# A second broadcast of B on TensorE, and the scan ahead of the next drive in units 0 to 2

## The chip, the cores and the metric

The kernel runs on the eight NeuronCores of one Trainium2 chip. Each core computes one of the eight batch elements of a decoder layer, with the same program and without talking to the others. The metric is device time in microseconds, of the slowest of the eight cores. A core has TensorE (PE: matmuls, with their weight loads as PEld), VectorE (DVE), ScalarE (ACT) and GpSimd (POOL) for arithmetic, and SyncE (SP), which here only issues DMAs. The engines run their own instruction lists in order and meet through semaphores.

## The reference, cut to what matters

The layer is a Mamba-style state-space block, then a cross attention and a router with a mixture of biases. The change touches the start of the scan of the first block.

```python
proj = hidden_states @ W_in.T                      # 112 tokens, 1024 -> 2 x 2048
x, gate = (proj[..., :D_IN], proj[..., D_IN:])
x = jax.nn.silu(causal_conv(x))                    # 4 taps
ssm = x @ W_x.T
ts, Bm, Cm = (ssm[..., :R], ssm[..., R:R + N], ssm[..., R + N:])   # R = 64, N = 16
ts, Bm, Cm = rms_forward(ts), rms_forward(Bm), rms_forward(Cm)
dt = jax.nn.softplus(ts @ W_dt.T + b_dt)
def step(state, inp):
    dA = jnp.exp(dt_t[..., None] * A)
    state = state * dA + (dt_t * u_t)[..., None] * B_t[:, None, :]
    y = jnp.einsum('bdn,bn->bd', state, C_t)
_, ys = jax.lax.scan(step, init, xs)
y = (ys + x * D) * jax.nn.silu(gate)
return y @ W_out.T
```

## The kernel before, in words

The 2048 channels lie as 16 tiles of 128 partitions; time (112 steps) is the free axis. The scan is cut into 32 **units**. A unit is one pair of channel tiles (`ST = 2`) and one group of four states (`NU = 4`): unit q works on pair q // 4 and group q % 4, so units 0 to 3 are the four groups of the first pair. For each unit

- ACT computes `decay` = exp(dt x A) in eight activations of 128x111 (L376, function `decays`), into one of two PSUM tensors `decay0` and `decay1`, each two banks wide. The first column of every row in them has to be zero; that is a memset (L702), done once for each tensor.
- DVE computes the **drive** u x B of 128x896 (L752, `drive`) into one of three buffers, and then the **scan** (L762, `scan`) over decay and drive, into one of four buffers `h`.
- POOL multiplies h by C (L283), and PE adds the products up and turns them into `y` (L444, `sum_states`). The scan of unit q waits for the sum of unit q - 4, because of the four buffers.

B and C have to stand in all 128 partitions: tensor `bc_all`, with 16 states x (B, C) x 112. It is filled in two ways. Group 0 comes by PE: four matmuls with a one-hot weight pick a row of `bc` and spread it over all partitions (L499, `broadcast`), into PSUM tensor `y`; ACT copies it to `bc_all` (L363, `bc_copy`). It is done for B (s = 0) and later for C (s = 1), and the second waits until the first is copied. Groups 1 to 3 come by DMA: SP stores `bc` in DRAM (L237) and reads it back three times with a partition broadcast, 448 KB each (L241), signalled by `bc_in[0]` to `bc_in[2]` (`bc_in1` to `bc_in3` in the instruction lists).

Ahead of this stands a short chain: the conv of the last x tile (L695), `ssm` (L704), its square `ssm_sq` (L706), the mean by one matmul of PE (L584), the inverse root on ACT (L329, L331), `ts` and `bc` on DVE (L708, L709), `dt_tiles(0)` on PE (L489), softplus on ACT (L335, L339, L345), `step_sizes` (L715) and `drive_inputs` (L725, u = dt x x) on DVE. The step sizes come in five parts; part 0 is the two tiles of the first pair, part 1 the next two. PE fills its time with the gate projection, 16 tiles of eight matmuls (L461, tile `shared`), each after a weight tile of 512 KB that SP loads into 11 slots (L226). A matmul on float32 is two rows in the trace. All orders are written out by hand; none is set by a scheduler.

DVE's order at the start is: `step_sizes(0)`, `drive_inputs(0)`, `drive(0)`, then for each q the loop body, where the next drive stands ahead of the scan, with `drive(1)` behind `scan(0)` as the exception:

```python
            for q in range(UNITS):
                if 0 < q < UNITS - 1:
                    drive(q + 1)
                ...                      # step_sizes, drive_inputs, silu_gate, gated, where due
                scan(q)
                if q == 0:
                    drive(1)
```

Of the kernel before, what the change touches and what calls it, by code (L numbers as in the profile page):

```python
# [17 lines left out]
L, H = 112, 1024  # L18
DI, NS, R, KC = 2048, 16, 64, 4
SK, E = 375, 64  # L20
P = 128
NI, NK = DI // P, H // P
HALF = H // 2
SSM = R + 2 * NS
# [6 lines left out]
ST = 2  # L31
NU = 4
SUBS = NI // ST
UPS = NS // NU
# [47 lines left out]
def decoder_layer(nc, x, ctx, ctx_t, w_in, w_out, w_x, w_dt, consts, means, w_router, b_router, e_bias, out):  # L82
    bc_rows = nc.dram_tensor("bc_rows", (NS, 2 * L), F32, kind="Internal").ap()
    with ExitStack() as stack:
        def sb(name, shape):
            return stack.enter_context(nc.sbuf_tensor(name, shape, F32))
# [4 lines left out]
        def sem(name):  # L91
            return stack.enter_context(nc.semaphore(name))
# [17 lines left out]
        ts = sb("ts", [R + 1, L])  # L110
        bc = sb("bc", [SSM, L])
        bc_all = sb("bc_all", [P, NS, 2, L])
        soft = sb("soft", [P, 3, W])
        gate = sb("gate", [P, 3, W])
        sg = sb("sg", [P, NI, L])
# [65 lines left out]
        xd_ready = sem("xd_ready")  # L181
        ssm_full, ssm_copied, sq_ready, mean_full = sem("ssm_full"), sem("ssm_copied"), sem("sq_ready"), sem("mean_full")
        ms_log, ms_rs, ts_ready, bc_ready = sem("ms_log"), sem("ms_rs"), sem("ts_ready"), sem("bc_ready")
        bc_full, bc_copied, bc_stored = sem("bc_full"), sem("bc_copied"), sem("bc_stored")
        bc_in = [sem(f"bc_in{c}") for c in range(1, UPS)]
        z_full, z_abs, z_exp, z_log = sem("z_full"), sem("z_abs"), sem("z_exp"), sem("z_log")
# [104 lines left out]
        def _(act):  # L291
# [96 lines left out]
            soft_exp(0)  # L388
            soft_log(0)
            bc_copy(0)  # L390
            act.wait_ge(decay_zero, 2)
            act.wait_ge(a_ready, 1)
            decays(0, range(NU * ST))
            bc_copy(1)
            for q in range(UNITS):
                if q < UNITS - 1:
                    decays(q + 1, range(NU * ST))
                if q % UPS == 1 and q >= UPS:
                    y_rows(q // UPS - 1)
                if q in SOFT_ACT:  # L400
                    soft_abs(SOFT_ACT[q])
                    soft_exp(SOFT_ACT[q])
                if q in LOG_ACT:
                    soft_log(LOG_ACT[q])
                if q in GATE_ACT:
                    gate_exp(GATE_ACT[q])
                    gate_log(GATE_ACT[q])
                    gate_sigmoid(GATE_ACT[q])
# [32 lines left out]
        def _(pe):  # L441
# [48 lines left out]
                                     start=True, stop=True)  # L490
                last.then_inc(z_full, 1)

            def broadcast(s):

                if s:
                    pe.wait_ge(bc_copied, s)
                for n in range(NU):
                    pick = ident[R:SSM, R + 2 * n + s:R + 2 * n + s + 1].to_broadcast([2 * NS, P])
                    last = pe.matmul(YB[:, n * L:(n + 1) * L], lhsT=pick, rhs=bc[R:SSM, :],  # L499
                                     start=True, stop=True)  # L500
                last.then_inc(bc_full, 1)

            def sum_states(q):

# [72 lines left out]
            gate_tile(0, range(0, 5))  # L577
            for i in range(NI - 3, NI):
                ssm_tile(i)
            gate_tile(0, range(5, 8))  # L580
            gate_tile(1, range(0, 2))
            pe.wait_ge(mean_in, 16)
            pe.wait_ge(sq_ready, 1)
            pe.matmul(M[0][0:SSM, 0:L], lhsT=mean_w[:, :], rhs=ssm_sq[:, :], start=True, stop=True).then_inc(mean_full, 1)  # L584
            gate_tile(1, range(2, 7))
            pe.wait_ge(wdt_in, 16)
            pe.wait_ge(ones_ready, 2)
            pe.wait_ge(ts_ready, 1)
            dt_tiles(0)
            pe.wait_ge(bc_ready, 1)  # L590
            broadcast(0)
            gate_tile(1, range(7, 8))
            gate_tile(2, range(0, 6))
            broadcast(1)
            gate_tile(2, range(6, 8))
            for q in range(UNITS):
                if q in DT_PE:
                    dt_tiles(DT_PE[q])
# [67 lines left out]
        def _(dve):  # L666
# [31 lines left out]


            dve.wait_ge(conv_step, (KC - 1) * NI)  # L700
            for s in range(DECAYS):
                dve.memset(decay[s][:, :, :, 0:1].rearrange("p n i t -> p (n i) t"), 0.0).then_inc(decay_zero, 1)  # L702
            dve.wait_ge(ssm_full, 1)
            dve.tensor_copy(ssm[:, :], YB[0:SSM, 0:L]).then_inc(ssm_copied, 1)  # L704
            dve.wait_ge(ssm_copied, 1)
# [34 lines left out]
            def drive(q):  # L740

                sub, n0 = q // UPS, NU * (q % UPS)
                p = dt_part(ST * sub)
                dve.wait_ge(u_ready, p + 1)
                if q == 0:
                    dve.wait_ge(bc_copied, 1)
                elif q < UPS:
                    dve.wait_ge(bc_in[q - 1], 16)
                if q >= DRIVES:
                    dve.wait_ge(scan_done, q - DRIVES + 1)  # L750
                i0 = ST * (sub % 2)
                dve.tensor_tensor(drv[:, q % DRIVES, :, :, :],  # L752
                                  u[:, i0:i0 + ST, :].unsqueeze(1).to_broadcast([P, NU, ST, L]),
                                  bc_all[:, n0:n0 + NU, 0, :].unsqueeze(2).to_broadcast([P, NU, ST, L]),
                                  ALU.mult).then_inc(drive_done, 1)

            def scan(q):
# [9 lines left out]
            step_sizes(0)  # L767
            drive_inputs(0)
            drive(0)
            for q in range(UNITS):  # L770
                if q in DRIVE_DVE and DRIVE_DVE[q] != 1:
                    drive_inputs(DRIVE_DVE[q])
                if 0 < q < UNITS - 1:
                    drive(q + 1)
                if q in STEP_DVE:
                    step_sizes(STEP_DVE[q])
# [4 lines left out]
                if q % UPS == 2 and q >= UPS:  # L781
                    gated(q // UPS - 1)
                scan(q)
                if q == 0:
                    drive(1)
                if q == UNITS - 1:

                    dve.wait_ge(scan_done, UNITS)
# [109 lines left out]
```

## Time and profile before

| | us |
|---|---|
| median of 3 runs | 194.31 (193.77, 194.31, 196.42) |
| profiled execution, its own time | 192.76 |
| its span on the slowest core (core 4) | 191.0 |
| its spans on the eight cores | 185.9 to 191.0 |

A span goes from a core's first to its last instruction; the time holds 1.76 us more than the longest span. The profile is taken on core 4 unless a core is named. "Busy" leaves out waiting and issuing. The granted clock is the share of its full clock (2.4 GHz) that TensorE had.

### The profile page before, as it was taken

To read this page: it belongs to the slowest core of one execution; us is meant where nothing else is said; L and a number is where in the kernel's file an instruction comes from. 1 tells how busy PE (TensorE), PEld (TensorE's weight loads), DVE (VectorE), ACT (ScalarE), POOL (GpSimd) and SP (SyncE) were. 2 spreads that over 40 slices of the span, in tenths; PEclk is the share of its full clock that TensorE was granted. 3 is DMA by queue.
4 is the path that set the end of the run, shared out by engine and by line. 5 is a ranking of instruction groups with operands and counts; after the bars stand their busy time and mean duration, and the time that the engine had idled before them with its cause. 6 is when DMAs were issued, how large, how long until landed. Compare 5 with 4: busy or idle time off the path is not lost.

```text
span 191.0 us, 3044 instructions; the slowest of 8 cores (185.9 to 191.0 us)
## 1 busy us (share of the span) xinstructions
PE 165.3 (87%) x1081; PEld 136.1 (71%) x1081; DVE 138.2 (72%) x188; ACT 115.8 (61%) x361; POOL 77.1 (40%) x51
## 2 busy tenths in 40 slices
PE   6399999999967899998797727999989879999983
PEld 6399999999866798897697613756537377457671
DVE  0615554453549999999998999999999993334564
ACT  2235322325796879789989697886696894022141
POOL 1000101011040858457574674866585772930000
PEclk9859999999996579999999995899999969999997
DMA  5999999992079999999998943367000000000003
GB/s 128 290 306 339 325 302 235 369 318 119 6 181 251 347 347 345 266 221 185 227 222 275 297 183 126 116 189 221 37 0 0 0 0 0 5 0 0 0 0 96
DMA packets 9416, 32.82 MB, mean 172 GB/s; under 512 B 1298, under 2 KB 1650, under 8 KB 9209
## 3 DMA queue, kind: packets, MB, share of 16 engines
q1 hardware_dynamic: 8890, 32.08, 57.3%
q10 hardware_dynamic: 512, 0.56, 1.1%
q8 instruction: 8, 0.13, 0.3%
q14 instruction: 6, 0.05, 0.1%
HBM read 32.17 MB, written 0.47 MB: 171 GB/s over the span
## 4 chain that ended last, share of the span: by engine, by line
PE 48%; DVE 27%; DMA 9%; ACT 8%; issue 4%; POOL 1%; SPq 0%; DVEq 0%; ACTq 0%; POOLq 0%
PE decay L461 16%; DVE h L762 15%; PE y L444 9%; PE shared L534 8%; DVE drv L752 5%; PE shared L461 5%; ACT decay L376 5%; DMA bc_all<-bc_rows 4%; PE decay L630 3%; DMA rows<-x 3%; DMA bc_rows<-bc 1%; PE y L472 1%; PE y L643 1%; PE decay L444 1%; POOL h L283 1%
## 5 line engine op out<-in xcount | busy, mean ns | idle before, releaser
L283 POOL TENSOR_TENSOR h<-h,bc_all 128x896 f32<-128x896 f32 x31 | 65.6, 2116 | 46.6 <-DVE h L762 46.6
L376 ACT ACTIVATE decay<-dt,a_neg 128x111 f32<-128x111 f32 x256 | 73.4, 339 | 16.9 <-DVE h L762 16.7
L762 DVE TENSOR_TENSOR_SCAN h<-decay,drv 128x896 f32<-128x896 f32 x32 | 64.3, 2013 | 0.9 <-ACT decay L376 0.9
L444 PE MATMUL y<-ident,h 128*112 128x128 f32 x256 | 35.2, 289 | 7.1 <-POOL h L283 7.0
L444 PEld LDWEIGHTS y<-ident,h 128*112 128x112 f32 x256 | 30.7, 142 | 12.9 <-POOL h L283 11.0
L461 PE MATMUL shared<-xnT,wr 128*128 128x112 f32 x256 | 35.0, 294 | 1.4 <-DVE dt L715 1.4
L752 DVE TENSOR_TENSOR drv<-u,bc_all 128x896 f32<-128x896 f32 x32 | 34.3, 1071 | 2.4 <-DMA bc_all<-bc_rows 2.2
L461 PEld LDWEIGHTS shared<-xnT,wr 128*128 128x128 f32 x256 | 33.3, 209 | 1.8 <-DVE dt L715 1.6
L461 PE MATMUL decay<-xnT,wr 128*128 128x112 f32 x256 | 32.5, 288 | 0.0
L534 PE MATMUL shared<-wr,v 128*112 128x512 f32 x64 | 31.9, 623 | 0.0
L461 PEld LDWEIGHTS decay<-xnT,wr 128*128 128x128 f32 x256 | 31.8, 205 | 0.0
L695 DVE SCALAR_TENSOR_TENSOR xs<-decay,cst,xs 128x111 f32<-128x111 f32 (+2 forms) x48 | 15.9, 332 | 17.8 <-ACT xs L321 16.6
L321 ACT ACTIVATE xs<-decay,cst 128x112 f32<-128x112 f32 x16 | 7.1, 443 | 21.9 <-PE decay L461 21.9
L268 POOL TENSOR_TENSOR xd<-xs,cst 128x448 f32<-128x448 f32 x4 | 3.7, 932 | 40.9 <-ACT xs L317 40.9
L534 PEld LDWEIGHTS shared<-wr,v 128*112 128x112 f32 x64 | 10.8, 188 | 8.7 <-issue 8.7
L302 ACT COPY xnT<-decay 128x448 f32<-128x448 f32 (+1 forms) x4 | 1.9, 486 | 12.5 <-PE decay L444 12.5
L444 PE MATMUL y<-ident,y_t 112*128 112x112 f32 x16 | 3.4, 294 | 6.3 <-ACT y_t L385 6.3
L444 PEld LDWEIGHTS y<-ident,y_t 112*128 112x128 f32 x16 | 1.9, 149 | 9.6 <-ACT y_t L385 9.0
L288 POOL TENSOR_TENSOR kT<-kT,kmean_all 128x375 f32<-128x375 f32 x8 | 7.0, 911 | 3.4 <-ACT kmean_all L418 3.4
L669 DVE BATCH_NORM_STATS2 stats<-rows 112x6 f32<-112x512 f32 (+1 forms) x8 | 4.3, 556 | 4.8 <-DMA rows<-x 4.6
L560 PE MATMUL y<-ident 128*128 128x128 f32 x30 | 5.2, 343 | 1.6 <-POOL ident L261 1.6
L736 DVE TENSOR_TENSOR v<-y,sg 128x224 f32<-128x224 f32 x8 | 3.1, 385 | 4.6 <-PE y L444 4.6
(118 smaller groups left out, 132.4 us busy)
## 6 DMA issues: line engine op xcount, KB each, us to landing
wr<-w_in SPq DMA_DIRECT2D x32, 512.0 KB, 16.0
wr<-w_out SPq DMA_DIRECT2D x16, 512.0 KB, 15.8
kv<-ctx SPq DMA_DIRECT2D x1, 1500.0 KB
kT<-ctx_t SPq DMA_DIRECT2D x1, 1500.0 KB, 35.4
bc_all<-bc_rows SPq DMA_DIRECT2D x3, 448.0 KB, 6.6
wx<-w_x SPq DMA_DIRECT2D x1, 768.0 KB, 14.9
wdt<-w_dt SPq DMA_DIRECT2D x1, 520.0 KB
rw<-w_router SPq DMA_DIRECT2D x1, 256.0 KB, 11.5
```

The costliest lines, as they stand in the source:

```text
L283: pool.tensor_tensor(hc, hc, c_n, ALU.mult).then_inc(hc_done, 1)
L288: pool.tensor_tensor(kT[:, k, :], kT[:, k, :], kmean_all[:, :], ALU.add).then_inc(kT_centred, 1)
L321: act.activation(xs[:, i, :], XB[i % 4][:, 0:L], ACT.Identity, bias=cb[:, i:i + 1], scale=cw[:, i, KC - 1:KC]).then_inc(conv_started, 1)
L376: ins = act.activation(decay[q % DECAYS][:, n, i, 1:L], dt[:, tile, 1:L], ACT.Exp, scale=a_neg[:, tile, n0 + n:n0 + n + 1])
L444: return pe.matmul(o, lhsT=i, rhs=ident[0:k, 0:k], start=start, stop=stop, is_transpose=True)
L461: last = pe.matmul(o, lhsT=w[:, k * P:(k + 1) * P], rhs=xnT[:, k, :], start=(k == 0), stop=(k == NK - 1))
L534: last = pe.matmul(OUT[k][0:L, :], lhsT=v[:, t, :], rhs=w[:, k * HALF:(k + 1) * HALF], start=(t == 0), stop=(t == NI - 1))
L560: pe.matmul(o[:, 0:P], lhsT=ident[:, :], rhs=ident[:, :], start=True, stop=True)
L630: last = pe.matmul(SCORE[0:L, 0:SK], lhsT=xnT[:, k, :], rhs=kT[:, k, :], start=(k == 0), stop=(k == NK - 1))
L695: dve.scalar_tensor_tensor(xs[:, i, back:L], XB[i % 4][:, 0:L - back], cw[:, i, KC - 1 - back:KC - back], xs[:, i, back:L], ALU.mult, ALU. ...
L752: dve.tensor_tensor(drv[:, q % DRIVES, :, :, :], u[:, i0:i0 + ST, :].unsqueeze(1).to_broadcast([P, NU, ST, L]), bc_all[:, n0:n0 + NU, 0, : ...
L762: dve.tensor_tensor_scan(h[:, q % STATES, :, :, :].rearrange("p n i t -> p (n i t)"), D[q % DECAYS][:, 0:NU * ST * L], drv[:, q % DRIVES, ...
```

## The change

Four edits that belong together:

- PE computes the broadcast of B of group 1 as well, into the first bank of `decay1`, right behind the one of group 0. DVE copies it to a new SBUF tensor `b1` and only then zeroes the first columns of `decay1` (`restart(1)`), which had stood early. ACT waits for that memset before the decays of unit 1. `drive(1)` reads `b1` in the place of what the DMA brings. The DMA stays, since C of group 1 and the later pairs use it.
- In the loop of DVE the scan of units 0 to 2 stands ahead of the drive of the next unit (`UPS - 1` is 3).
- On PE the mean matmul moves ahead of four gate matmuls.
- On PE five gate matmuls stand between the broadcasts of B and of C, in place of seven, and `gate_tile(2)` is done in one piece behind C.

```diff
@@ scalar
             bc_copy(0)
-            act.wait_ge(decay_zero, 2)
+            act.wait_ge(decay_zero, 1)
             act.wait_ge(a_ready, 1)
             decays(0, range(NU * ST))
             bc_copy(1)
+            act.wait_ge(decay_zero, 2)
@@ tensor
-            gate_tile(0, range(5, 8))
-            gate_tile(1, range(0, 2))
+            gate_tile(0, range(5, 6))
             pe.wait_ge(mean_in, 16)
             pe.wait_ge(sq_ready, 1)
             pe.matmul(M[0][0:SSM, 0:L], lhsT=mean_w[:, :], rhs=ssm_sq[:, :], start=True, stop=True).then_inc(mean_full, 1)
-            gate_tile(1, range(2, 7))
+            gate_tile(0, range(6, 8))
+            gate_tile(1, range(0, 3))
...
             dt_tiles(0)
             pe.wait_ge(bc_ready, 1)
-            broadcast(0)
-            gate_tile(1, range(7, 8))
-            gate_tile(2, range(0, 6))
-            broadcast(1)
-            gate_tile(2, range(6, 8))
+            broadcast(0, 0, YB).then_inc(bc_full, 1)
+            broadcast(0, NU, DA[1]).then_inc(b1_full, 1)
+            gate_tile(1, range(3, 8))
+            pe.wait_ge(bc_copied, 1)
+            broadcast(1, 0, YB).then_inc(bc_full, 1)
+            gate_tile(2)
@@ vector, drive(q)
                 if q == 0:
                     dve.wait_ge(bc_copied, 1)
+                elif q == 1:
+                    dve.wait_ge(b1_copied, 1)
                 elif q < UPS:
                     dve.wait_ge(bc_in[q - 1], 16)
...
+                b_n = b1[:, :, :] if q == 1 else bc_all[:, n0:n0 + NU, 0, :]
@@ vector
             drive(0)
+            dve.wait_ge(b1_full, 1)
+            dve.tensor_copy(b1[:, :, :].rearrange("p n t -> p (n t)"), DA[1][:, 0:NU * L]).then_inc(b1_copied, 1)
+            dve.wait_ge(b1_copied, 1)
+            restart(1)
             for q in range(UNITS):
...
-                if 0 < q < UNITS - 1:
+                if UPS - 1 <= q < UNITS - 1:
                     drive(q + 1)
...
                 scan(q)
-                if q == 0:
-                    drive(1)
+                if q < UPS - 1:
+                    drive(q + 1)
```

TensorE's list around the mean matmul (L584), before. `shared1` is the bank that takes the gate, `x3` means three in a row:

```order
L472 MATMUL y<-xs,wx 96x112 [waits x_silu] x3
L461 MATMUL shared1<-xnT,wr 128x112 x3
L461 MATMUL shared1<-xnT,wr 128x112 [waits w_in6]
L461 MATMUL shared1<-xnT,wr 128x112
L584 MATMUL shared0<-ssm_sq,mean_w 96x112 [waits sq_ready,mean_in]
L461 MATMUL shared1<-xnT,wr 128x112 x5
```

And after:

```order
L475 MATMUL y<-xs,wx 96x112 [waits x_silu] x3
L464 MATMUL shared1<-xnT,wr 128x112
L584 MATMUL shared0<-ssm_sq,mean_w 96x112 [waits sq_ready,mean_in]
L464 MATMUL shared1<-xnT,wr 128x112 x2
L464 MATMUL shared1<-xnT,wr 128x112 [waits w_in6]
L464 MATMUL shared1<-xnT,wr 128x112 x2
```

One gate matmul stands between the last of `ssm` and the mean, where five stood; behind it there are five as before.

TensorE's list from the broadcasts on, before:

```order
L499 MATMUL y<-bc,ident 128x112 [waits bc_ready]
L499 MATMUL y<-bc,ident 128x112 x3
L461 MATMUL shared1<-xnT,wr 128x112
L461 MATMUL shared1<-xnT,wr 128x112 [waits w_in7]
L461 MATMUL shared1<-xnT,wr 128x112 x5
L499 MATMUL y<-bc,ident 128x112 [waits bc_copied]
L499 MATMUL y<-bc,ident 128x112 x3
```

And after:

```order
L500 MATMUL y<-bc,ident 128x112 [waits bc_ready]
L500 MATMUL y<-bc,ident 128x112 x3
L500 MATMUL decay1<-bc,ident 128x112 x4
L464 MATMUL shared1<-xnT,wr 128x112 x5
L500 MATMUL y<-bc,ident 128x112 [waits bc_copied]
L500 MATMUL y<-bc,ident 128x112 x3
L464 MATMUL shared1<-xnT,wr 128x112 [waits w_in7]
L464 MATMUL shared1<-xnT,wr 128x112 x7
```

Four matmuls into `decay1` came in, two gate matmuls went behind the broadcast of C.

VectorE's list from `drive(0)` to the scan of unit 2, before (`bc_in1` is the landing of group 1):

```order
L752 TENSOR_TENSOR drv<-u,bc_all 128x896 [waits bc_copied,u_ready]
L762 SCALAR_TENSOR_TENSOR h<-decay0,drv 128x896 [waits drive_done,decay_ready]
L752 TENSOR_TENSOR drv<-u,bc_all 128x896 [waits bc_in1,u_ready]
L752 TENSOR_TENSOR drv<-u,bc_all 128x896 [waits bc_in2,u_ready]
L715 SCALAR_TENSOR_TENSOR dt<-shared0,soft 128x224 [waits z_log]
L725 TENSOR_TENSOR u<-dt,xs 128x224 [waits dt_ready]
L762 SCALAR_TENSOR_TENSOR h<-decay1,drv 128x896 [waits drive_done,decay_ready]
L752 TENSOR_TENSOR drv<-u,bc_all 128x896 [waits scan_done,bc_in3,u_ready]
L762 SCALAR_TENSOR_TENSOR h<-decay0,drv 128x896 [waits drive_done,decay_ready]
```

And after:

```order
L761 TENSOR_TENSOR drv<-u,bc_all 128x896 [waits bc_copied,u_ready]
L780 COPY b1<-decay1 128x448 [waits b1_full]
L706 MEMSET decay1 128x8 [waits b1_copied]
L771 SCALAR_TENSOR_TENSOR h<-decay0,drv 128x896 [waits drive_done,decay_ready]
L761 TENSOR_TENSOR drv<-u,b1 128x896 [waits b1_copied,u_ready]
L721 SCALAR_TENSOR_TENSOR dt<-shared0,soft 128x224 [waits z_log]
L731 TENSOR_TENSOR u<-dt,xs 128x224 [waits dt_ready]
L771 SCALAR_TENSOR_TENSOR h<-decay1,drv 128x896 [waits drive_done,decay_ready]
L761 TENSOR_TENSOR drv<-u,bc_all 128x896 [waits bc_in2,u_ready]
L771 SCALAR_TENSOR_TENSOR h<-decay0,drv 128x896 [waits drive_done,decay_ready]
L761 TENSOR_TENSOR drv<-u,bc_all 128x896 [waits scan_done,bc_in3,u_ready]
```

The copy and the memset came in ahead of the scan of unit 0. The drive of unit 2, which waits for `bc_in2`, went from ahead of the step sizes of part 1 to behind the scan of unit 1.

## Rows read from the trace of the kernel before

**Rows 1.** The page: the span, DVE and PEclk in 40 slices of 4.8 us.

```profile
span 191.0 us, 3044 instructions; the slowest of 8 cores (185.9 to 191.0 us)
...
DVE  0615554453549999999998999999999993334564
...
PEclk9859999999996579999999995899999969999997
```

**Rows 2.** Spans and granted clocks of three of the eight cores.

```profile
core 1: 187.9 us, clock 0.959
...
core 4: 191.0 us, clock 0.923
...
core 7: 187.4 us, clock 0.950
```

**Rows 3.** The chain of work that ended last, core 4: start, us, what.

```profile
48.31 2.85 DMA bc_rows<-bc
...
52.03 8.52 DMA bc_all<-bc_rows
```

**Rows 4.** DVE in order of time, core 4: start, duration, [idle before it, ended by].

```profile
46.00 0.31 DVE L706 TENSOR_TENSOR ssm_sq<-ssm 96x112 f32<-96x112 f32 x1
...
48.01 0.27 DVE L709 TENSOR_TENSOR bc<-ssm,ssm_rs 32x112 f32<-32x112 f32 x1
...
50.49 0.40 DVE L725 TENSOR_TENSOR u<-dt,xs 128x224 f32<-128x224 f32 x1
50.93 1.09 DVE L752 TENSOR_TENSOR drv<-u,bc_all 128x896 f32<-128x896 f32 x1
52.91 2.02 DVE L762 TENSOR_TENSOR_SCAN h<-decay,drv 128x896 f32<-128x896 f32 x1 [0.89 <-ACT decay L376]
57.15 2.19 DVE L752 TENSOR_TENSOR drv<-u,bc_all 128x896 f32<-128x896 f32 x2 [2.22 <-DMA bc_all<-bc_rows]
59.26 0.38 DVE L715 SCALAR_TENSOR_TENSOR dt<-shared,soft 128x224 f32<-128x224 f32 x1
...
59.98 2.02 DVE L762 TENSOR_TENSOR_SCAN h<-decay,drv 128x896 f32<-128x896 f32 x1
...
65.81 0.62 DVE L730 TENSOR_TENSOR sg<-shared,gate 128x448 f32<-128x448 f32 x1
66.34 2.02 DVE L762 TENSOR_TENSOR_SCAN h<-decay,drv 128x896 f32<-128x896 f32 x1
```

**Rows 5.** ACT in order of time, core 4.

```profile
50.58 2.30 ACT L376 ACTIVATE decay<-dt,a_neg 128x111 f32<-128x111 f32 x8
52.81 0.52 ACT L363 COPY bc_all<-y 128x448 f32<-128x448 f32 x1
...
56.26 0.39 ACT L345 ACTIVATE soft<-soft 128x224 f32<-128x224 f32 x1
```

**Rows 6.** PE in order of time, core 4.

```profile
46.61 0.36 PE L584 MATMUL shared<-ssm_sq,mean_w 96*96 96x112 f32 x2
...
48.73 1.14 PE L499 MATMUL y<-bc,ident 32*128 32x112 f32 x8
49.80 1.81 PE L461 MATMUL shared<-xnT,wr 128*128 128x112 f32 x14
51.54 1.14 PE L499 MATMUL y<-bc,ident 32*128 32x112 f32 x8
...
59.70 3.75 PE L461 MATMUL shared<-xnT,wr 128*128 128x112 f32 x16 [1.38 <-DVE dt L715]
```

**Rows 7.** The same two steps of part 1 on core 1.

```profile
58.51 0.38 DVE L715 SCALAR_TENSOR_TENSOR dt<-shared,soft 128x224 f32<-128x224 f32 x1
...
56.81 0.39 ACT L345 ACTIVATE soft<-soft 128x224 f32<-128x224 f32 x1
```

**Rows 8.** And on core 7.

```profile
57.98 0.38 DVE L715 SCALAR_TENSOR_TENSOR dt<-shared,soft 128x224 f32<-128x224 f32 x1
...
54.34 0.39 ACT L345 ACTIVATE soft<-soft 128x224 f32<-128x224 f32 x1
```

**Rows 9.** A stretch, core 4: busy time (instructions) of each engine, granted clock, DMA.

```profile
45.00:53.00 8.00, 7.73 (x61) 7.16 (x62) 3.09 (x8) 6.08 (x17) 0.93 (x1) 1.00 0.03 8
```

**Rows 10.** PE in order of time, core 4: sixteen sums, twice.

```profile
131.05 1.91 PE L444 MATMUL y<-ident,h 128*112 128x128 f32 x16
...
154.59 3.55 PE L444 MATMUL y<-ident,h 128*112 128x128 f32 x16
```

More of the change, by code:

```diff
@@ L112, in decoder_layer @@
         bc_all = sb("bc_all", [P, NS, 2, L])
+        b1 = sb("b1", [P, NU, L])
         soft = sb("soft", [P, 3, W])
@@ L183, in decoder_layer @@
         ms_log, ms_rs, ts_ready, bc_ready = sem("ms_log"), sem("ms_rs"), sem("ts_ready"), sem("bc_ready")
+        b1_full, b1_copied = sem("b1_full"), sem("b1_copied")
         bc_full, bc_copied, bc_stored = sem("bc_full"), sem("bc_copied"), sem("bc_stored")
@@ L491, in dt_tiles, with broadcast @@
                 last.then_inc(z_full, 1)
-            def broadcast(s):
-                if s:
-                    pe.wait_ge(bc_copied, s)
+            def broadcast(s, first, o):
                 for n in range(NU):
[L498 to L501, printed above, removed]
+                    row = R + 2 * (first + n) + s
+                    last = pe.matmul(o[:, n * L:(n + 1) * L], lhsT=ident[R:SSM, row:row + 1].to_broadcast([2 * NS, P]),
+                                     rhs=bc[R:SSM, :], start=True, stop=True)
+                return last
             def sum_states(q):
@@ L700, in _, with restart @@
             dve.wait_ge(conv_step, (KC - 1) * NI)
-            for s in range(DECAYS):
+            def restart(s):
                 dve.memset(decay[s][:, :, :, 0:1].rearrange("p n i t -> p (n i) t"), 0.0).then_inc(decay_zero, 1)
+            restart(0)
             dve.wait_ge(ssm_full, 1)
@@ L751, in drive @@
                 i0 = ST * (sub % 2)
+                b_n = b1[:, :, :] if q == 1 else bc_all[:, n0:n0 + NU, 0, :]
                 dve.tensor_tensor(drv[:, q % DRIVES, :, :, :],
                                   u[:, i0:i0 + ST, :].unsqueeze(1).to_broadcast([P, NU, ST, L]),
-                                  bc_all[:, n0:n0 + NU, 0, :].unsqueeze(2).to_broadcast([P, NU, ST, L]),
+                                  b_n.unsqueeze(2).to_broadcast([P, NU, ST, L]),
                                   ALU.mult).then_inc(drive_done, 1)
```

## The prediction

> **What bounds the kernel now.** I read the page first [rows 1]: VectorE's line of 40 slices shows nines from the 13th slice (57 us) to the 33rd (about 154 us), with one 8 among them. In that stretch VectorE is the bound: whatever starts its run of scans earlier should move all that follows. In front of it the digits are 3, 5 and 4, so VectorE waits there, and the question is for what. The cores next: core 4 sets the time with 191.0 us, cores 1 and 7 end at 187.9 and 187.4, and none before 185.9 [rows 1, 2]. The chain of waits names the store and reload of B and C as part of what ended last: 2.85 us for the store and 8.52 for the last reload [rows 3]. The instruction list of VectorE then shows the hole itself: the scan of unit 0 ends at 54.93, the drive of unit 1 starts at 57.15, and 2.22 us of idle time end with the DMA [rows 4]. From there on VectorE runs without a gap: drives 1 and 2 to 59.34, the step sizes of part 1 at 59.26 (neighbours overlap by about 0.1 us in these rows), scan 1 at 59.98, scan 3 at 66.34. So VectorE is behind by a DMA that lands too late, and what decides the gain is what comes next once the drive of unit 1 no longer waits for it.
>
> **The sum, step by step, on core 4.**
>
> The mean matmul. `ssm_sq` is done at 46.31 and the matmul starts only at 46.61 [rows 4, 6], since five gate matmuls run ahead of it. With one ahead, it starts a wake-up after 46.31; I take 46.36, 0.25 us earlier. ACT, `ts`, `bc` and `dt_tiles(0)` follow it directly, and so does the scan of unit 0, which starts 0.03 us after the decays that end at 52.88 [rows 4, 5]. Scan 0 then starts at 52.66 and ends at 54.68. Gain so far 0.25 us.
>
> The copy of `b1` and the memset, ahead of scan 0. Drive 0 ends at 52.02 before, 51.77 after [rows 4]. No row shows a copy of 448 columns by VectorE. Bounds: not under 0.27 us, what a 112-column operation takes, nor over 0.62, the 448-column product with one operand in PSUM [both rows 4]. I take 0.62, the row of equal width. It then ends at 52.43, and a memset of eight columns behind a wait adds about 0.1 us: 52.53, ahead of the 52.66 at which the decays release the scan anyway. Nothing on the path at this price, with 0.13 us to spare; a copy 0.3 us dearer would cost 0.17. Its input is there: broadcast 0 would start 0.3 us earlier than 48.73 and takes 1.07 us to the next row [rows 6], the second one is done by about 50.6.
>
> By the Trainium skill (VectorE: DVE Perf Modes, the section on the TRN2 errata) an operation out of PSUM takes 120 cycles plus its columns at 0.96 GHz, so (120 + 448) / 960 = 0.59 us, an estimate; by it the spare time is 0.16 us.
>
> The broadcasts and ACT. PE now has, from broadcast 0 at about 48.43, eight passes of it, eight of the one for `b1`, ten gate passes (five matmuls) and broadcast 1. Before, it had eight, fourteen, eight. Eight broadcast passes take 1.07 us (48.73 to 49.80), fourteen gate passes 1.74 (49.80 to 51.54), so 0.124 each [rows 6]: 48.43 + 1.07 + 1.07 + 1.24 = 51.81, and 1.14 more is 52.95, where it ended at 52.68 before. ACT copies C at 52.81 [rows 5], which it had been free to do right behind the decays; now the decays end at 52.63 but C is there only at 52.95, so the copy starts at about 53.0, 0.19 us later than before. The decays of unit 1 and the softplus of part 1 follow on ACT without a gap, so the last log of part 1 ends at 56.65 + 0.19 = 56.84. `dt_tiles(1)` on PE, behind two extra gate matmuls and the new broadcast, is done by about 55.1, and ACT asks for it at 55.65: covered, with 0.5 us. The new wait of ACT for the memset is over at 52.53, ahead of 53.4 when it asks.
>
> The drive of unit 1. It needs `b1` (52.4) and no DMA: it starts at scan 0's end, 54.6, and is done by 55.7.
>
> What is late next: the step sizes of part 1 stand ahead of scan 1 on VectorE and wait for that log. They start at 56.86, where they stood at 59.26. But drive 2, done before them in the old order, is still owed: 0.98 us from start to start of the next. It also stands right ahead of its own scan now. From `u` to drive 0, a dependent pair, the next starts 0.04 us after the end (50.89 to 50.93), an independent one 0.1 before it [rows 4], so 0.14 is lost once. The gain on core 4 is 59.26 - 56.86 - 0.98 - 0.14 = **1.28 us**; scan 3, at 66.34 before, should start near 65.06.
>
> The other two landings. The drives of units 1 and 2 ran as one piece from 57.15, so group 2 was there by 58.25; drive 2 now asks at 59.5. Group 3 landed by 52.03 + 8.52 = 60.55 [rows 3], drive 3 asks at 62.5. Both are hidden, with 1.3 us and 2 us. POOL's product of unit 0 needs the copy of C, at 53.5, and the scan, at 54.7: no change. Its product of unit 1 needs group 1, at 57.15, and scan 1, at 59.6.
>
> What rides along at no cost. Gate tiles 1 to 3 free their weight slots up to 1.5 us later, so SP issues up to four weight loads later; they queue behind six others that are in flight, and no wait of PE for a weight shows anywhere behind 45 us. The sum of unit 0 on PE came after a wait for POOL; gate tile 3 now ends near 56.9, as POOL does. The bank of decay 1 is free, since the conv is over.
>
> **The other cores.** With the same four terms a core gains (start of its step sizes of part 1) - (end of its log) - 1.33 us. Core 1: 58.51 - 57.20 - 1.33 = -0.02 [rows 7]. Core 7: 57.98 - 54.73 - 1.33 = 1.92 [rows 8]. Those are the ends; the gain is as large as the DMA was late on that core. Cores 1 and 7 stand at 187.9 and 187.4 [rows 2], so core 4 stays the last, at 189.7 us.
>
> From there to the end VectorE carries the shift and the tail is a chain behind its last scan. The profiled execution would go from 192.76 to 191.5 us. It is 1.55 below the median of the runs shown, and the same 1.3 off that gives **193.0 us**, a gain of 0.7%. A measurement of this kernel can tell about 2% from no change.
>
> **The rivals.**
>
> *Nothing reaches the clock on the wall.* The slowest core of an execution need not be one on which the reload was late. On core 1 the gain is nil, and a landing one microsecond earlier on core 4 takes 1.0 of its 1.28 us. For it: the idle time before drive 1 is a matter of how the DMAs of eight cores fall. Against it: core 4 is the slowest partly because of it. Time 194.1.
>
> *TensorE's clock stays up.* After the wait at 59.70 sixteen passes take 3.75 us [rows 6]; the clock line is at 6, 5 and 7 there and at 6 in the tail [rows 1], and the sums at 154.59 take 3.55 where others take 1.91 [rows 10]. In the new order PE has no wait before about 60. The fall behind 58 us is off the path, since the buffers of h give four units of slack; only the one in the tail is on it, worth 3.55 - 1.91 = 1.64. If the shift moves it out of the way: 193.0 - 1.6 = 191.4. Against it: nothing in the change touches the waits that stand before them.
>
> *TensorE's clock falls at the start: slower than before.* PE now has one gate matmul, 0.26 us of work, and then waits for `ssm_sq` from about 45.75 to 46.31. The stretch from 45 to 53 us has clock 1.00 [rows 9], PE being busy for 7.73 of its 8 us. At the lower of the two clocks a gate pass takes 3.75 / 16 = 0.234 us against 0.129, 0.105 more. From the mean to the end of broadcast 1 there are 10 + 4 + 8 + 8 + 10 + 8 = 48 passes: 5.0 us. The copy of C then starts at 58.0, the log ends at 61.9, and with 1.12 for drive 2 that is 3.8 us later than now: 198.1. It turns into a loss from some 12 slow passes on. The wait is too short for me to give it much.
>
> The Trainium skill (TensorE: Matmul & The Clock Gate, Part 1) says that "the default state is throttled, and activity releases the throttle"; it speaks against taking work away from ahead of a wait, and would make this the case if the activity lost here counted.
>
> *The change does not do what it says.* If group 2 lands more than 1.3 us later than now, drive 2 is the one that waits, with its scan right behind. Core 4's reload of group 3 took 8.52 us; a group 2 that took as long would land at 60.1, and cost 0.6: 193.6.
>
> **How the numbers follow.** Chances: the forecast 0.52, nothing 0.22, clock up 0.13, clock down at the start 0.07, a late group 2 0.06. The forecast's own range is 191.7 to 194.3: a core gain between 0 and 1.92, the copy's bounds inside it, and 0.6 us for the clock waits of the middle. To hold 8 in 10 the range takes in nothing (up to 195.2, since the three runs shown differ by 2.6 us) and part of clock up: 190.8 to 195.2. Faster by over 2% (under 190.4): half of clock up, with more than the tail restored, 0.07. Slower by over 2% (over 198.2): most of clock down, 0.05. Within 2%: 0.88.
>
> **What the new profile would show.** The mean matmul 0.05 us behind `ssm_sq`; the copy of `b1` at about 0.6 us, and scan 0 still released by the decays; drive 1 straight behind scan 0; an idle time of about 1.2 us on VectorE ahead of the step sizes of part 1, ended by the log on ACT, on every core and of the same length; no VectorE wait on a DMA of `bc_all`. The distance from `bc` to scan 3, 18.33 us on core 4 now, should fall to 17.3 (with the 0.25 ahead of `bc` on top). I am wrong if scan 0 is released by the memset or the copy, if the log of part 1 ends more than 0.5 us later than it did, if drive 2 or 3 waits for its DMA, or if the shift at scan 3 is gone at the last scan.

## The result, and the profile after

The changed kernel takes **194.96 us** (median of 14 runs, 193.71 to 196.76), the kernel before 193.61 in the same runs. The ratio is **1.0091**, 95% interval 1.0053 to 1.0128: slower by 0.9%, where I forecast 0.7% faster. It lies in the stated range, but on the wrong side. The ratios, here and below, compare only fast runs, those in which neither die of four cores lagged behind the other at a lower clock, so they are not the quotients of the medians; the profiled executions of the changed kernel, e1 and e7 were slow ones.

Spans and clocks of the cores in the profiled execution (194.21 us), to be read beside [rows 2]:

```profile
core 0: 186.6 us, clock 0.961
core 1: 191.9 us, clock 0.926
core 2: 187.3 us, clock 0.967
core 3: 186.3 us, clock 0.957
core 4: 192.3 us, clock 0.934
core 5: 185.9 us, clock 0.968
core 6: 191.7 us, clock 0.933
core 7: 187.4 us, clock 0.941
```

Two kinds of cores: 1, 4 and 6 near 192, the others near 187. VectorE in order of time on one of each kind, core 0 first; it answers to [rows 4].

```profile
46.84 0.27 DVE L715 TENSOR_TENSOR bc<-ssm,ssm_rs 32x112 f32<-32x112 f32 x1
...
50.76 0.61 DVE L780 COPY b<-decay 128x448 f32<-128x448 f32 x1
51.45 0.07 DVE L706 MEMSET decay<- 128x8 f32 x1
51.73 2.02 DVE L771 TENSOR_TENSOR_SCAN h<-decay,drv 128x896 f32<-128x896 f32 x1 [0.21 <-ACT decay L378]
53.67 1.06 DVE L761 TENSOR_TENSOR drv<-u,b 128x896 f32<-128x896 f32 x1
55.87 0.39 DVE L721 SCALAR_TENSOR_TENSOR dt<-shared,soft 128x224 f32<-128x224 f32 x1 [1.14 <-ACT soft L347]
...
58.54 1.06 DVE L761 TENSOR_TENSOR drv<-u,bc_all 128x896 f32<-128x896 f32 x1
59.71 2.02 DVE L771 TENSOR_TENSOR_SCAN h<-decay,drv 128x896 f32<-128x896 f32 x1
...
64.16 2.01 DVE L771 TENSOR_TENSOR_SCAN h<-decay,drv 128x896 f32<-128x896 f32 x1
```

Core 4:

```profile
45.20 0.31 DVE L712 TENSOR_TENSOR ssm_sq<-ssm 96x112 f32<-96x112 f32 x1
...
47.11 0.27 DVE L715 TENSOR_TENSOR bc<-ssm,ssm_rs 32x112 f32<-32x112 f32 x1
...
59.09 0.39 DVE L721 SCALAR_TENSOR_TENSOR dt<-shared,soft 128x224 f32<-128x224 f32 x1 [4.06 <-ACT soft L347]
...
67.38 2.02 DVE L771 TENSOR_TENSOR_SCAN h<-decay,drv 128x896 f32<-128x896 f32 x1
```

Both lost the wait for the DMA and both have one for the log of part 1. It is 1.14 us on core 0 and 4.06 on core 4. From `bc` to scan 3 it is 64.16 - 46.84 = 17.32 us on core 0, and 67.38 - 47.11 = 20.27 on core 4. What differs is on PE, core 0 and then core 4:

```profile
48.53 1.05 PE L500 MATMUL decay<-bc,ident 32*128 32x112 f32 x8
49.52 1.37 PE L464 MATMUL shared<-xnT,wr 128*128 128x112 f32 x10
50.81 1.14 PE L500 MATMUL y<-bc,ident 32*128 32x112 f32 x8
51.88 2.04 PE L464 MATMUL shared<-xnT,wr 128*128 128x112 f32 x16
53.76 0.61 PE L492 MATMUL shared<-ts,wdt 65*128 65x112 f32 x4
```

```profile
45.66 0.40 PE L584 MATMUL shared<-ssm_sq,mean_w 96*96 96x112 f32 x2 [0.57 <-DVE ssm_sq L712]
...
47.83 1.14 PE L500 MATMUL y<-bc,ident 32*128 32x112 f32 x8
48.81 1.05 PE L500 MATMUL decay<-bc,ident 32*128 32x112 f32 x8
49.79 1.66 PE L464 MATMUL shared<-xnT,wr 128*128 128x112 f32 x10
51.38 2.04 PE L500 MATMUL y<-bc,ident 32*128 32x112 f32 x8
53.35 3.75 PE L464 MATMUL shared<-xnT,wr 128*128 128x112 f32 x16
56.90 0.92 PE L492 MATMUL shared<-ts,wdt 65*128 65x112 f32 x4
```

The same instructions, at the same pace up to 49.8 us; then sixteen gate passes take 3.75 us where core 0 takes 2.04. The stretch from 50 to 57 us has a granted clock of 0.55 on core 4 and 1.00 on core 0. In the next two lines, core 4 first, the numbers with brackets are the busy times of PE, PEld, DVE, ACT and POOL, and the number right behind them is the clock:

```profile
50.00:57.00 7.00, 7.00 (x35) 6.61 (x35) 4.70 (x5) 4.73 (x17) 2.09 (x1) 0.55 0.67 161
```

```profile
50.00:57.00 7.00, 7.00 (x62) 6.79 (x62) 5.54 (x8) 6.64 (x24) 2.09 (x1) 1.00 0.76 198
```

PE is busy for all 7 us in both; on core 4 the clock goes to the lower of its two levels and PE does 35 matmul passes in place of 62. `dt_tiles(1)` (L492) is the last of them on the path: it ends at 57.8 on core 4, and the log follows late. I call that a **fall**: a clock below full that begins within 6 us behind `bc`. In all runs of this study the falls begin 2.6 to 5.9 us behind `bc`, and the next stretch at a lower clock begins no earlier than 9.6. The last `v` of VectorE (L742, `y` times the gate), where the tail begins, comes 158.73 - 46.84 = 111.9 us behind `bc` on core 0 and 164.37 - 47.11 = 117.3 on core 4, so the 2.95 us at scan 3 have become 5.4:

```profile
158.73 0.39 DVE L742 TENSOR_TENSOR v<-y,sg 128x224 f32<-128x224 f32 x1 [2.48 <-PE y L447]
```

```profile
164.37 0.39 DVE L742 TENSOR_TENSOR v<-y,sg 128x224 f32<-128x224 f32 x1 [3.75 <-PE y L447]
```

1.27 of that is the longer wait shown here, and about 1.2 came between. These 2.4 us need no fall. Core 7 did not fall, and has them as well:

```profile
45.24 0.27 DVE L715 TENSOR_TENSOR bc<-ssm,ssm_rs 32x112 f32<-32x112 f32 x1
...
62.56 2.02 DVE L771 TENSOR_TENSOR_SCAN h<-decay,drv 128x896 f32<-128x896 f32 x1
...
159.45 0.39 DVE L742 TENSOR_TENSOR v<-y,sg 128x224 f32<-128x224 f32 x1 [3.74 <-PE y L447]
```

Its scan 3 is on time, 17.32 us behind `bc`. From scan 3 to the last v it takes 96.9 us, core 4 takes 97.0 and core 0 takes 94.6. The kernel before has both lengths too: 163.04 - 66.34 = 96.7 us on core 4, where the last v waits 3.72 us, and 160.00 - 65.59 = 94.4 on core 1, where it waits 2.48.

What a fall itself costs is read at the step sizes and at scan 3.

### The profile page after: what moved, and what is told of

It is laid out like the page before. It is cut to its first block, busy times and chain, and to the rows that moved or that the text cites. A ratio compares the mean times of both kernels' runs of the same rounds, so it can differ in the third digit from the quotient of the medians.

```text
span 192.3 us, 3062 instructions; the slowest of 8 cores (185.9 to 192.3 us)
## 1 busy us (share of the span) xinstructions
PE 167.6 (87%) x1089; PEld 136.7 (71%) x1089; DVE 138.7 (72%) x189; ACT 116.1 (60%) x361; POOL 77.2 (40%) x51
## 4 chain that ended last, share of the span: by engine, by line
PE 37%; DVE 31%; DMA 16%; ACT 7%; issue 7%; SPq 0%; DVEq 0%; ACTq 0%
DVE h L771 18%; DMA wr<-w_in 16%; PE shared L535 8%; PE y L447 8%; DVE drv L761 7%; PE decay L464 5%; PE shared L464 5%; ACT decay L378 4%; PE decay L632 3%; PE y L500 2%; PE y L645 1%; PE decay L447 1%; DVE v L742 1%; DVE res L869 1%; PE decay L656 1%
## 5 line engine op out<-in xcount | busy, mean ns | idle before, releaser
L447 PE MATMUL y<-ident,h 128*112 128x128 f32 x256 | 36.2, 294 | 6.3 <-POOL h L285 6.2
L447 PEld LDWEIGHTS y<-ident,h 128*112 128x112 f32 x256 | 31.6, 144 | 11.9 <-POOL h L285 10.0
L464 PE MATMUL shared<-xnT,wr 128*128 128x112 f32 x256 | 34.2, 289 | 0.0
L761 DVE TENSOR_TENSOR drv<-u,bc_all 128x896 f32<-128x896 f32 x31 | 33.2, 1073 | 0.1
L464 PE MATMUL decay<-xnT,wr 128*128 128x112 f32 x256 | 30.7, 276 | 2.5 <-DMA wr<-w_in 2.5
L464 PEld LDWEIGHTS shared<-xnT,wr 128*128 128x128 f32 x256 | 32.6, 205 | 0.3 <-issue 0.2
L464 PEld LDWEIGHTS decay<-xnT,wr 128*128 128x128 f32 x256 | 29.4, 192 | 3.2 <-DVE xs L697 2.4
L561 PE MATMUL y<-ident 128*128 128x128 f32 x30 | 6.0, 379 | 1.6 <-POOL ident L263 1.6
L721 DVE SCALAR_TENSOR_TENSOR dt<-shared,soft 128x448 f32<-128x448 f32 (+1 forms) x5 | 2.7, 530 | 6.4 <-ACT soft L347 6.4
L561 PEld LDWEIGHTS y<-ident 128*128 128x128 f32 x30 | 5.5, 284 | 1.6 <-POOL ident L263 1.6
```

Of the source, the lines that this page charges most:

```text
L447: return pe.matmul(o, lhsT=i, rhs=ident[0:k, 0:k], start=start, stop=stop, is_transpose=True)
L464: last = pe.matmul(o, lhsT=w[:, k * P:(k + 1) * P], rhs=xnT[:, k, :], start=(k == 0), stop=(k == NK - 1))
L561: pe.matmul(o[:, 0:P], lhsT=ident[:, :], rhs=ident[:, :], start=True, stop=True)
L761: dve.tensor_tensor(drv[:, q % DRIVES, :, :, :], u[:, i0:i0 + ST, :].unsqueeze(1).to_broadcast([P, NU, ST, L]), b_n.unsqueeze(2).to_broadc ...
```

## The experiments

Fourteen runs, each beside the kernel before on the same chip. "Fell" counts the cores of the profiled execution that fell within 6 us behind `bc`; "log" is the distance from `bc` to the step sizes of part 1 on the cores that did not (given for the versions that have the second broadcast). The kernel before, unaltered: 0 of 8.

| run | ratio (95%) | fell | log, us |
|---|---|---|---|
| changed kernel | 1.0091 (1.0053 to 1.0128) | 3 of 8 | 9.03 |
| e12, again | 1.0093 (1.0039 to 1.0146) | 5 of 8 | 9.03 |
| e1, mean matmul back | 0.9984 (0.9938 to 1.0031) | 4 of 8 | 9.03 |
| e2, wait filled | 1.0075 (1.0037 to 1.0114) | 4 of 8 | 9.03 |
| e3, broadcasts split | 1.0147 (1.0080 to 1.0215) | 6 of 8 | 9.38 |
| e4, mean matmul alone | 1.0040 (0.9998 to 1.0082) | 0 of 8 | - |
| e6, 8 more narrow passes | 0.9992 (0.9945 to 1.0038) | 2 of 8 | - |
| e7, 8 more full passes | 1.0029 (0.9990 to 1.0067) | 0 of 8 | - |
| e13, 16 more narrow | 1.0059 (0.9981 to 1.0138) | 6 of 8 | - |
| e14, 16 more full | none (two runs) | 0 of 8 | - |
| e9, order of drives alone | 0.9970 (0.9921 to 1.0018) | 0 of 8 | - |
| e10, before, wide | 0.9994 (0.9959 to 1.0029) | 0 of 8 | - |
| e11, wide with zeros | 0.9982 (0.9941 to 1.0022) | 0 of 8 | 8.67 |
| e5, wide | 0.9946 (0.9910 to 0.9983) | 0 of 8 | 8.77 |
| e8, wide, C late | 0.9894 (0.9854 to 0.9935) | 0 of 8 | 8.34 |

**e1, the mean matmul put back.**

```diff
-            gate_tile(0, range(5, 6))
+            gate_tile(0, range(5, 8))
+            gate_tile(1, range(0, 2))
...
-            gate_tile(1, range(3, 8))
+            gate_tile(1, range(7, 8))
+            gate_tile(2, range(0, 4))
...
-            gate_tile(2)
+            gate_tile(2, range(4, 8))
```

> The changed kernel with one part undone: five gate matmuls stand ahead of the mean matmul again, as in the kernel before; the second broadcast, the copy and the order of drives stay. In the profile of the changed kernel the granted clock fell to 0.50 between 50 and 57 us on cores 1, 4 and 6, and there the step sizes of part 1 started 2.9 us later than on the others. Theory A, the wait of 0.57 us in front of the mean matmul takes TensorE's clock down a few microseconds later: with the wait gone no core falls there, the distance from bc to scan 3 is 17.3 to 17.5 us on all eight, and the time is 193.0, or 1% under the changed kernel. Theory B, sixteen broadcast passes in a row of 32 rows each do it: two or three cores fall as before and the time stays within 0.3% of the changed kernel, 195. Theory C, chance of these executions: no difference to either.

The time came out as theory A had it, but the profile does not bear theory A out: four cores fell without any wait there. Core 4 of this run:

```profile
48.06 1.05 PE L500 MATMUL decay<-bc,ident 32*128 32x112 f32 x8
49.04 1.57 PE L464 MATMUL shared<-xnT,wr 128*128 128x112 f32 x10
50.54 2.05 PE L500 MATMUL y<-bc,ident 32*128 32x112 f32 x8
```

Only eight gate passes stand between the broadcast of C and `dt_tiles(1)` here, not sixteen, so a fall costs 1.3 to 2.2 us at the step sizes, not 2.95. That makes 0.8 to 1.7 us; the run lies 1%, or 2 us, under the changed kernel, and what the rest is, no run shows. Judging by the time alone I would have kept a wrong cause.

**e2, the wait filled.**

```diff
             gate_tile(0, range(5, 6))
+            keep_warm(2, U)
```

> The changed kernel with its order kept and two matmuls of 128x128 (four passes, 0.48 us, results not used) put into the wait ahead of the mean matmul. Theory A, the wait takes the clock down: no core falls at 50 us, time 193.0 to 193.3, since the mean matmul is at most 0.1 us later. Theory B, the sixteen broadcast passes: cores fall as in the changed kernel, 195.

The four passes took 0.62 us, and 0.12 us of the wait was left. Four cores fell, 1.0075. Theory A is out.

**e3, gate matmuls between the two broadcasts of B.**

```diff
             broadcast(0, 0, YB).then_inc(bc_full, 1)
+            gate_tile(1, range(3, 6))
             broadcast(0, NU, DA[1]).then_inc(b1_full, 1)
-            gate_tile(1, range(3, 8))
+            gate_tile(1, range(6, 8))
```

> The changed kernel with three gate matmuls (six passes, 0.75 us) between the broadcast of group 0 and the one of group 1, and two behind, instead of five behind; the wait ahead of the mean matmul stays. The copy of b1 then starts about 0.3 us later at most and still ends by the time the decays of unit 0 are done. Theory B, sixteen broadcast passes in a row: fewer or no cores fall, time 193.2. Theory A, the wait: two or three cores fall as in the changed kernel, 195.

Six fell, 1.0147, the slowest of all; more than either theory had expected. That the sixteen passes stand in a row is not what matters.

**e4, the mean matmul alone,** in the kernel before, with the gate matmuls around the mean matmul split as in the change.

```diff
-            gate_tile(0, range(5, 8))
-            gate_tile(1, range(0, 2))
+            gate_tile(0, range(5, 6))
...
-            gate_tile(1, range(2, 7))
+            gate_tile(0, range(6, 8))
+            gate_tile(1, range(0, 3))
...
-            gate_tile(1, range(7, 8))
-            gate_tile(2, range(0, 6))
+            gate_tile(1, range(3, 8))
+            gate_tile(2, range(0, 2))
...
-            gate_tile(2, range(6, 8))
+            gate_tile(2, range(2, 8))
```

> The kernel before with the mean matmul alone moved, one gate matmul ahead of it instead of five, and all else as before: no second broadcast, the order of drives of before. Theory A, the wait takes the clock down by itself: cores fall at 50 us, ACT gets C up to 1.5 us later, but the drive of unit 1 waits for its DMA anyway, so the time is 193.6 to 195. Theory B: no core falls there, the chain is 0.2 us shorter and the time is 193.4, the same as before.

No core fell. The ratio of 1.004 can't be told from 1.

**e5, wide broadcasts.** What was left was the third broadcast as such. A pass of it uses 32 rows of the array.

```diff
-            dve.tensor_tensor(bc[R:SSM, :], ssm[R:SSM, :], ssm_rs[R:SSM, 1, :], ALU.mult)
+            dve.tensor_tensor(bc[:, :], ssm[:, :], ssm_rs[:, 1, :], ALU.mult)
...
-                    last = pe.matmul(o[:, n * L:(n + 1) * L], lhsT=ident[R:SSM, row:row + 1].to_broadcast([2 * NS, P]),
-                                     rhs=bc[R:SSM, :], start=True, stop=True)
+                    last = pe.matmul(o[:, n * L:(n + 1) * L], lhsT=ident[0:SSM, row:row + 1].to_broadcast([SSM, P]),
+                                     rhs=bc[:, :], start=True, stop=True)
```

> The changed kernel, all orders kept; only the broadcasts contract over 96 partitions in place of 32: bc is computed for all 96 rows of ssm in the same one instruction, and the one-hot weight picks the same row. So far TensorE's clock fell between 2 and 5 us behind bc on 3 of 8 cores of the changed kernel, on 4 of 8 with the mean matmul put back, 4 of 8 with the wait filled, 6 of 8 with the broadcasts split, and on none of the kernel before, nor with the mean matmul moved alone. That speaks against the wait, and for 24 broadcast passes (8 more than before) within 5 us. Theory B2, passes that use 32 of 128 rows count as little work for the clock: with 96 rows no core, or one, falls, distance bc to scan 3 is 17.3 us on all, time 192.8 to 193.3. Theory D, it is the number of passes or instructions and not their rows (or the reading of a broadcast weight): 3 to 5 cores fall, 195.

No core fell, and the changed kernel becomes 0.5% faster than the one before; its interval lies wholly under those of the changed kernel and of e12. Core 4:

```profile
47.95 1.06 PE L500 MATMUL y<-bc,ident 96*128 96x112 f32 x8
48.84 1.06 PE L500 MATMUL decay<-bc,ident 96*128 96x112 f32 x8
49.74 1.28 PE L464 MATMUL shared<-xnT,wr 128*128 128x112 f32 x10
50.85 1.06 PE L500 MATMUL y<-bc,ident 96*128 96x112 f32 x8
51.75 1.95 PE L464 MATMUL shared<-xnT,wr 128*128 128x112 f32 x16
```

**e6 and e7, narrow or full passes added to the kernel before.** Both go into columns of `decay1` that nothing reads.

```diff
             broadcast(0)
+            for _ in range(4):
+                pe.matmul(D[1][0:P, 896:896 + L], lhsT=ident[R:SSM, R:R + 1].to_broadcast([2 * NS, P]), rhs=bc[R:SSM, :], start=True, stop=True)
```

and for e7, in the same place:

```diff
+            for _ in range(4):
+                pe.matmul(D[1][0:L, 896:896 + L], lhsT=xnT[:, 1, :], rhs=xnT[:, 0, :], start=True, stop=True)
```

> The kernel before with four more broadcast matmuls (eight passes of 32 rows, 1.0 us) behind the broadcast of B, into unused columns of a bank; nobody reads them. Nothing else of the change is in it. Theory B2: two to six of eight cores fall between 2 and 6 us behind bc, and the time goes to 194.5 to 195.5, since C and the softplus of part 1 come 2 to 3 us late on those cores. Theory D or the change's other parts: no core falls, time 193.3 to 193.8.

> The same place, number of passes and columns as the run with four more broadcast matmuls, but each contracts over all 128 rows, with dense operands (two tiles of the turned input). Theory B2: no core falls, time 193.3 to 193.8. Theory D, the number of passes: as many cores fall as with the narrow ones.

Two of eight against none, and no difference in time: the direction, but too few to tell. The 194.49 us of e6 lie at the edge of the 194.5 to 195.5 expected with a fall, but the kernel before took 194.10 beside it, and the ratio is 0.9992. Hence the double dose.

**e13 and e14, the same with `range(8)`.**

> The kernel before with eight more broadcast matmuls (sixteen passes of 32 rows, 2 us) behind the broadcast of B, twice the dose of the run with four; nobody reads them. If narrow passes are what takes the clock down, at least five of eight cores fall between 1 and 7 us behind bc (two of eight with half the dose), and the time goes to 196 or more. If it was something else in the changed kernel and the two of eight were chance: none to two cores fall, 195.

> The same place and number of passes (sixteen), over all 128 rows. Narrow passes as the cause: no core falls, and C and the softplus of part 1 are 2 us later by the work alone, 194.5 to 195.5. Number of passes as the cause: as many cores fall as with the narrow ones.

Six of eight against none. Core 2 of e13 and core 2 of e14:

```profile
49.18 1.95 PE L593 MATMUL decay<-bc,ident 32*128 32x112 f32 x16
51.05 2.38 PE L461 MATMUL shared<-xnT,wr 128*128 128x112 f32 x14
53.37 2.04 PE L499 MATMUL y<-bc,ident 32*128 32x112 f32 x8
```

```profile
48.27 1.82 PE L593 MATMUL decay<-xnT 128*112 128x112 f32 x16
49.94 1.73 PE L461 MATMUL shared<-xnT,wr 128*128 128x112 f32 x14
51.59 1.14 PE L499 MATMUL y<-bc,ident 32*128 32x112 f32 x8
```

The time of e13 missed: 194.8 for 196 expected, and its interval includes 1. So these two runs show the fall and not a loss of time. On five of the six cores that fell, the drive of unit 1 waited for the DMA of B as well, which covered part of the fall: it had cost core 5, without that wait, 11.92 - 10.37 = 1.55 us at the step sizes against core 1, while core 6, which waited for the DMA and did not fall, stood at 11.85 by the wait alone. In the kernel before, that DMA is a cover; the change took it away. The two executions of e14, 192.45 and 196.05, are too few to judge its 194.5 to 195.5. Its passes also use 112 columns of the array where the narrow ones use 128.

**e9, the order of drives alone.**

```diff
-                if 0 < q < UNITS - 1:
+                if UPS - 1 <= q < UNITS - 1:
                     drive(q + 1)
...
-                if q == 0:
-                    drive(1)
+                if q < UPS - 1:
+                    drive(q + 1)
```

> The kernel before with one edit: in units 0 to 2 VectorE scans ahead of the next drive. No second broadcast, nothing moved on TensorE. The drive of unit 1 still waits for its DMA; the drive of unit 2 moves off that wait. My theory (the loss of the change is all clock, made by the extra narrow passes): no core falls between 2 and 6 us behind bc, the step sizes of part 1 start 1 us earlier on each core (9 to 11 us behind bc) but drive 2 is owed, so the time is 193.3 to 193.9, the same as before. Rival: the new order costs by itself, through the dependent pair drive and scan in units 1 and 2, and the time is 1% up.

No loss. Four cores, whose DMA landed early enough, have their step sizes at 8.7 to 8.8 us behind `bc` without any second broadcast, earlier than the 9.03 of the change; the other four, at 10.5 to 10.6, wait 2.6 to 2.7 us for the DMA.

**e10, wide broadcasts in the kernel before** (the edit of e5 on its `broadcast`).

> The kernel before with its two broadcasts over 96 rows in place of 32, as a control of the wide version of the changed kernel. Eight wide passes take 0.89 us from start to start where narrow ones take 0.98. Theory: nothing else waits for this in the kernel before, as the drive of unit 1 waits for its DMA: 193.3 to 194.1, no difference. Rival: the wide passes alone explain the gain of the wide changed kernel, by a higher clock later, and this run is 0.5% faster too.

No difference, so the gain of e5 needs the rest of the change.

**e11, wide with zeros.** `bc` stays at 32 rows, `dve.memset(bc[0:R, :], 0.0)` at the start, and the broadcasts contract over 96.

> The changed kernel with broadcasts over 96 rows of which 64 rows of the moving operand are zeros, set once at the start. If rows that take part are what counts for the clock, no core falls and the time is that of the wide version, 0.995 of before. If it is the data that toggle (zeros do no work), three or four cores of eight fall and the time is as the changed kernel's, 1.009.

No core fell, with 64 rows that multiply zeros. The ratio of 0.9982 is not told from that of e5, nor from 1; against e12, on the same chip, the median is 193.74 to 196.19, and the intervals of the two ratios do not overlap. Some 0.36 us of that is a shorter chain on cores that keep the clock (step sizes at 8.67 in place of 9.03); the rest, some 2 us, is within what the falls cost. **e12** is the changed kernel unaltered:

> The changed kernel itself once more, on the same chip as the run with zeros: a second sample of how many cores fall. Expected 2 to 5 of 8, and 1.005 to 1.013 of the kernel before.

Five of eight, 1.0093. A fall can begin early enough to cost more than on core 4 above; core 5 of e12:

```profile
49.50 2.48 PE L464 MATMUL shared<-xnT,wr 128*128 128x112 f32 x10
...
59.76 0.39 DVE L721 SCALAR_TENSOR_TENSOR dt<-shared,soft 128x224 f32<-128x224 f32 x1 [5.09 <-ACT soft L347]
```

Core 2 of e12 did not fall and shows the last rival of the prediction, the late group 2. Drive 2 waits for its landing, and scan 3 comes 18.38 us behind `bc` in place of 17.32:

```profile
60.19 1.09 DVE L761 TENSOR_TENSOR drv<-u,bc_all 128x896 f32<-128x896 f32 x1 [0.95 <-DMA bc_all<-bc_rows]
```

**e8, wide, and C copied late.** With the clock up, ACT is the limit ahead of the step sizes, and 0.5 us of it is the copy of C.

```diff
-            bc_copy(1)
...
                 if q in LOG_ACT:
                     soft_log(LOG_ACT[q])
+                if q == 0:
+                    bc_copy(1)
```

> The wide broadcasts in the changed kernel, and ACT copies C of group 0 only behind the softplus of part 1, in place of ahead of the decays of unit 1. The decays of unit 1 then start 0.5 us earlier and the log of part 1 ends 0.5 to 0.7 us earlier: distance bc to the step sizes of part 1 from 9.03 to 8.4 us, to scan 3 from 17.3 to 16.7. POOL's first product waits for C until about 9 us behind bc, 2 us later than now, which the four buffers of h hide. If wide broadcasts keep the clock up and the hiding holds: 192.3 to 192.8; if POOL's lateness comes through, at least 193.3.

191.73 us, **1.06% under the kernel before**, the fastest version of the study, and faster than the 192.3 to 192.8 expected. Core 4:

```profile
56.28 0.39 DVE L722 SCALAR_TENSOR_TENSOR dt<-shared,soft 128x224 f32<-128x224 f32 x1 [0.35 <-ACT soft L347]
...
59.08 1.96 PE L448 MATMUL y<-ident,h 128*112 128x128 f32 x8 [1.93 <-POOL h L285]
```

The wait for the log is down to 0.35 us. PE now waits for POOL, which waited for C, and runs its sums at half pace behind that; this lower clock, 11 us behind `bc`, is off the path: the last v comes 111.3 us behind `bc`, among the earliest of the eight cores.

Taken together: with 24 narrow passes behind `bc` in the orders of the change 22 of 40 cores fell; with 24 wide ones in their place, 0 of 24; with the 16 narrow ones of the kernel before and no more (itself, e4, e9), 0 of 24. Two things these runs do not separate: the narrow passes use rows 64 to 95 of the array and the wide ones 0 to 95, so it may be the number of rows or their place, and the weights are loaded over the same rows as the data.

## Why the prediction was wrong

- **The step that failed** is the one on the broadcasts and ACT: eight passes at 1.07 us, ten at 1.24, eight at 1.14. It priced the new broadcast by its own time and took for granted the clock of [rows 9]. On the five cores that kept the clock it held: step sizes 9.03 us behind `bc` (9.10 by the sum), scan 3 at 17.32 (17.30). On the three that fell, the clock went down behind the narrow passes, as it did in e12 and did not once they were wide (e5, e11), and the log came 2.95 us later. On core 4 scan 3 stood 18.33 us behind `bc` before and stands at 20.27 now, where 17.3 was forecast, and a sign that the prediction had named came: the log of part 1 more than 0.5 us later than it was.
- **The rival had the right effect with the wrong cause and price.** It put the fall down to the wait of 0.57 us ahead of the mean matmul; e1, e2 and e4 take that away. It had every pass from the mean on slow and the log 5.0 us later, 3.8 net of the DMA; the fall began only behind `bc`, and cost 2.95 to 4.0 us at the step sizes. It got 0.07 because I looked for idle time. The Trainium skill (TensorE: Matmul & The Clock Gate, Part 1) says that "activity releases the throttle". Here PE being busy was not enough: it was busy for 7.00 of 7 us while the clock stood at 0.55, and the measurement decides.
- **The metric is a maximum over eight cores,** and I argued about the slowest core of one profile. With a chance per core of about a half (22 of 40), an execution in which none falls is rare, and one core that falls can set the time; the gain on core 4 was worth nothing beside that. Nor was core 4 the slowest for its late DMA alone: from scan 3 to the last v it took 96.7 us and core 1 took 94.4, which is 2.3 of the 3.1 us between their spans, and the change does not touch it. Without falls the change is worth 0.5% (e5) or 0.2% (e11, not told from nothing), so the 0.7% was on the high side too.
- **The DMA's lateness was a gain to be had, and also a cover.** With the drive of unit 1 at the DMA's mercy, a late log cost little (e6, e13). Once it was gone the log was next, as the sum said, with nothing ahead of it.
- The mean matmul: 0.25 us expected. From `ssm_sq` to `bc` it went from 2.01 [rows 4] to 1.91 us, so 0.10; it starts 0.15 behind the end of `ssm_sq`, not 0.05. The sum also took broadcast 0 as 0.30 us earlier (48.43) where this term gives 0.25. Both are too small to matter.
- Right: the copy at 0.61 us (0.62), by the rule of the Trainium skill (VectorE: DVE Perf Modes, TRN2 errata) an estimated 0.59, and the 0.61 measured agrees with it; scan 0 still released by the decays, after 0.21 us of wait; a memset that nobody feels; no wait of VectorE for a DMA of `bc_all` there on any core of this profile.
- Half right: the idle time ahead of the step sizes is 1.14 us (about 1.2) and of one length on the five cores that kept the clock, but 4.1 on the other three. The 0.14 for the dependent pair was 0.19: drive 2 to scan 2 is 59.71 - 58.54 = 1.17 from start to start, against 0.98.

What stays open: what decides that one core falls and another, with the same instructions at the same pace up to there, does not; what decides between the two lengths from scan 3 to the last v (in e12 cores 5 and 7 fell and have the short one, cores 0 and 2 did not and have the long one), and whether a fall makes the long one likelier; and whether the small differences among e5, e10 and e11 are real.

## What to carry to other kernels

A matmul that is added to fill time on TensorE is not free just because the engine is idle: if it uses few rows of the array, look at the granted clock behind it on every core, not only at its own duration. Widening the contraction with rows that are there anyway, or with zeros, kept the clock at full here, and took no longer. And when a kernel's time is that of the slowest of eight cores, count cores before you average: an effect of 3 us on every second core is the whole result.

## What the runs showed of the hardware that was not expected

- The clock fell while TensorE was busy without a gap. In e1 its last idle time before the fall is one of 0.27 us ahead of the last `ssm` matmul, over 6 us earlier on core 4, and the kernel before has that one too. Of the four additions to the kernel before, sixteen passes over 32 rows were followed by a fall on 6 of 8 cores and eight by one on 2 of 8; sixteen and eight over 128 rows by none.
- Passes over 96 rows of which 64 hold zeros kept it up as well (0 of 8), so the zeros did no harm.
- Eight broadcast passes over 96 rows take 0.89 us from start to start (47.95 to 48.84), eight over 32 rows 0.98 (47.83 to 48.81): the wider ones were no dearer, but a little cheaper.
